# Cross-attention and a gated feed-forward on one core: reordered mask and output work, a fourth buffer of weights, another placement in SBUF

### Which function is being tuned?

```python
xn = layernorm(x)
scores = einsum('bsgrd,btgd->bgrst', xn, ctx) / 4 + mask        # 32 heads, 64 context rows
x = x + einsum('bgrst,btgd->bsgrd', softmax(scores), ctx)
xf = layernorm(x).reshape(-1, 512)
g = xf @ (w1 * w1_scale).T                                       # 512 -> 1792
u = xf @ (w3 * w3_scale).T
x = x + (silu(g) * u) @ (w2 * w2_scale).T                        # 1792 -> 512
```

### What was edited?

The first sequence: GpSimd takes the first power of the norm ahead of its mask operation, four of the token masks of the second half stand together, the transposition of row maxima of the second half moves ahead of the shift of the first, and VectorE instead of TensorE fills two of the four banks of the second half with masks. The buffer `e` of exponentials has four parts instead of three, so that waits on it go back one octet further. Spread and subtraction, one function before, are two with slots of their own, and the octets of the first pass and some norms stand one slot later. The first gate half of each pass multiplies all high parts first, and waits for the low part of the input only then. Output steps: the last step of a pass (but for the last pass) now runs its own output and the one before it as well, and the first two steps of the next pass have none. The tensors are allocated in another order, and small ones come last.

```diff
+EXPS = 4
-OCTET_AT = {OCTS * b + o: [5, SLOTS + 1, 2 * SLOTS + 1][b - 1] + 7 * o ...}
+OCTET_AT = {OCTS * b + o: [6, SLOTS + 1, 2 * SLOTS + 1][b - 1] + 7 * o ...}
+SPREAD = {at + 2: q for q, at in OCTET_AT.items()}
+SUBTRACT = {at + 2 + ((at + 2) % 3 == 1): q for q, at in OCTET_AT.items()}
-NORM_AT = {(1, 0): (None, 4), (1, 1): (34, 38), (2, 0): (35, 41), ...
+NORM_AT = {(1, 0): (None, 4), (1, 1): (35, 40), (2, 0): (36, 41), ...
...
+        maxs = sb("maxs", [P, 32])
+        max2 = sb("max2", [P, 2, 32])
+        ident = sb("ident", [P, P])
+        mask_split = sb("mask_split", [P, S], F32R)
         xs = sb("xs", [P, OCTS, B * S])
         kt = sb("kt", [P, B, GROUPS * HALVES, 32])
+        xn_hi = sb("xn_hi", [P, 2, OCTS, S], F32R)
+        xn_lo = sb("xn_lo", [P, 2, OCTS, S], F32R)
+        w_hi = sb("w_hi", [P, RING, 3, OCTS, P], F32R)
+        w_lo = sb("w_lo", [P, RING, 3, OCTS, P], F32R)
+        w_raw = sb("w_raw", [P, 3, RAW, OCTS, P])
+        h_hi = sb("h_hi", [P, H_BUFS, S], F32R)
+        h_lo = sb("h_lo", [P, H_BUFS, S], F32R)
         vp = sb("vp", [P, B, OCTS, 32])
...
             def hidden_half(n, kind):
-                if kind == 0 and n % CHUNKS == 0:
+                first = kind == 0 and n % CHUNKS == 0
+                if first:
                     pe.wait_ge(xn_hi_done, 2 * (b + 1))
-                    pe.wait_ge(xn_lo_done, 2 * (b + 1))
...
-                    last = pe.matmul(dst, w_hi[...], xn_lo[...], ...)
+                    if not first:
+                        last = pe.matmul(dst, w_hi[...], xn_lo[...], ...)
+                if first:
+                    pe.wait_ge(xn_lo_done, 2 * (b + 1))
+                    for o in range(OCTS):
+                        last = pe.matmul(dst, w_hi[...], xn_lo[...], ...)
...
-                if n >= LAG:
+                if n % CHUNKS >= LAG:
                     output_step(n - LAG)
+                if n % CHUNKS == CHUNKS - 1 and n < STEPS - 1:
+                    for m in range(n - LAG + 1, n + 1):
+                        output_step(m)
...
+            def spread(q):
+                shifted = e[:, q % EXPS, :, :]
+                dve.wait_ge(v_done, q - EXPS + 1)
+                link(dve.transpose(shifted..., maxs[...]...))
             def subtract(q):
-                shifted = e[:, q % 3, :, :]
-                dve.wait_ge(v_done, q - 2)
-                link(dve.transpose(shifted..., maxs[...]...))
+                shifted = e[:, q % EXPS, :, :]
                 dve.tensor_tensor(shifted, s_ps[:, :, 0:S], shifted, ALU.subtract).then_inc(m_done, 1)
...
+            dve.tensor_scalar(f_ps[:, 0:2, :]..., mask_sums[:, TILE:2 * TILE]..., 1.0, None,
+                              ALU.mult).then_inc(masks_half, 1)
...
-                if (j, i) == (1, 1):
-                    act.wait_ge(v_done, 1)
...
+            root_of(0)
+            pool.wait_ge(ln_root, 1)
             pool.wait_ge(const_act, 1)
             pool.tensor_tensor(mask_split[T:P, :], ...).then_inc(mask_done, 1)
             pool.wait_ge(mask_done, 1)
-            for k in range(2):
-                root_of(k)
+            root_of(1)
```

More of the change, by code:

```diff
@@ L92, in nt @@
     return 4 * b + 2 * which + j
-OCTET_AT = {OCTS * b + o: [5, SLOTS + 1, 2 * SLOTS + 1][b - 1] + 7 * o for b in range(1, B) for o in range(OCTS)}
+OCTET_AT = {OCTS * b + o: [6, SLOTS + 1, 2 * SLOTS + 1][b - 1] + 7 * o for b in range(1, B) for o in range(OCTS)}
 MASKED = [q for q in OCTET_AT if q >= 2 * OCTS and q % OCTS]
 SCORE = {at: q for q, at in OCTET_AT.items()}
+SPREAD = {at + 2: q for q, at in OCTET_AT.items()}
+SUBTRACT = {at + 2 + ((at + 2) % 3 == 1): q for q, at in OCTET_AT.items()}
 WEIGHT = {at + 4: q for q, at in OCTET_AT.items()}
 VALUE = {at + 5: q for q, at in OCTET_AT.items()}
-NORM_AT = {(1, 0): (None, 4), (1, 1): (34, 38), (2, 0): (35, 41), (2, 1): (SLOTS + 30, SLOTS + 35),
+NORM_AT = {(1, 0): (None, 4), (1, 1): (35, 40), (2, 0): (36, 41), (2, 1): (SLOTS + 30, SLOTS + 35),
            (3, 0): (SLOTS + 32, SLOTS + 38), (3, 1): (2 * SLOTS + 30, 2 * SLOTS + 35)}
@@ L119, in sem @@
             return ctx.enter_context(nc.semaphore(name))
+        maxs = sb("maxs", [P, 32])
+        max2 = sb("max2", [P, 2, 32])
+        ident = sb("ident", [P, P])
+        mask_split = sb("mask_split", [P, S], F32R)
         xs = sb("xs", [P, OCTS, B * S])
         kt = sb("kt", [P, B, GROUPS * HALVES, 32])
+        xn_hi = sb("xn_hi", [P, 2, OCTS, S], F32R)
[5 more added lines that the diff above has]
+        h_lo = sb("h_lo", [P, H_BUFS, S], F32R)
         vp = sb("vp", [P, B, OCTS, 32])
-        mask_split = sb("mask_split", [P, S], F32R)
         sel_p = sb("sel_p", [P, 2, HALVES, 32], F32R)
-        ident = sb("ident", [P, P])
         pick_top = sb("pick_top", [P, 8])
@@ L143, in build @@
         xn = sb("xn", [P, OCTS, S])
[L144 to L153, removed]
+        att = sb("att", [P, ATTS, S])
+        tops = att[:, 3, :].rearrange("p (j r k z) -> p j r k z", j=2, r=4, k=4)
+        mask_sums = sb("mask_sums", [P, S])
+        e = sb("e", [P, EXPS, 4, S])
         mask_raw = e[:, 1, 0, :]
@@ L160, in build @@
         rows = sb("rows", [P, S])
-        att = sb("att", [P, ATTS, S])
         scl = sb("scl", [P, CHUNKS, 3, OCTS])
-        w_raw = sb("w_raw", [P, 3, RAW, OCTS, P])
-        w_hi = sb("w_hi", [P, RING, 3, OCTS, P], F32R)
-        w_lo = sb("w_lo", [P, RING, 3, OCTS, P], F32R)
         top_sel = e[:, 2, 0:2, :].rearrange("p r s -> p (r s)").rearrange("p (z t) -> p z t", t=T)
@@ L173, in build @@
         zeros = h[:, :, :].rearrange("p k s -> p (k s)").bitcast(mybir.dt.bfloat16)[:, 0:BLOCK]
-        h_hi = sb("h_hi", [P, H_BUFS, S], F32R)
-        h_lo = sb("h_lo", [P, H_BUFS, S], F32R)
         s_ps = ctx.enter_context(nc.psum_tensor("s_ps", [P, 4, BLOCK], F32))
@@ L197, in build @@
         sums_done = sem("sums_done")
+        masks_half = sem("masks_half")
         mask_done = sem("mask_done")
@@ L242, in half_exp @@
         def half_exp(j, i):
-            return FOURS[j][:, :, i * S:(i + 1) * S], e[:, (2 * j + i) % 3, :, :]
+            return FOURS[j][:, :, i * S:(i + 1) * S], e[:, 2 * j + i, :, :]
         def half_out(j):
@@ L252, in t_bank @@
             if b == 0:
-                return f_ps[:, 2 + j, :]
+                return f_ps[:, 2 + j, :] if turned or which == 0 else s_ps[:, 2 + j, :]
             if (b, which) == (1, 0) and turned:
@@ L385, in half_masks, with half_rows @@
                           skip_group_check=True)
+            def half_rows(j):
+                if j == 0:
+                    pe.wait_ge(top_max, 1)
+                    half_masks(0, 0)
+                    half_masks(0, 1)
+                pe.wait_ge(top_max, 2 + j)
+                pe.transpose(FOURS[j][:, 3, 0:P], tops[:, j, :, :, :].rearrange("p r k z -> p (r k z)"), ident[:, :]).then_inc(top_turned, 1)
             def half_scores(j):
@@ L391, in half_scores @@
                 at = slice(j * TILE, (j + 1) * TILE)
[L392 to L402, removed]
+                half_masks(j, 2)
+                pe.wait_ge(rows_done, j + 1)
+                half_masks(j, 3)
+                if j == 1:
+                    pe.wait_ge(masks_half, 1)
                 for o in range(OCTS):
@@ L445, in sum_turn_input @@
                 for o in range(OCTS):
-                    last = pe.matmul(t_bank(0, 1, j)[:, o * P:(o + 1) * P], xs[:, o, tokens(0, j)], ident[:, :],
+                    last = pe.matmul(t_bank(0, 1, j, True)[:, o * P:(o + 1) * P], xs[:, o, tokens(0, j)], ident[:, :],
                                      start=(o == 0), stop=False, skip_group_check=True)
@@ L452, in sum_turn_attention @@
                 for o in range(OCTS):
-                    last = pe.matmul(t_bank(0, 1, j)[:, o * P:(o + 1) * P], att[:, o, j * TILE:(j + 1) * TILE], ident[:, :],
+                    last = pe.matmul(t_bank(0, 1, j, True)[:, o * P:(o + 1) * P], att[:, o, j * TILE:(j + 1) * TILE], ident[:, :],
                                      start=False, stop=(o == OCTS - 1), skip_group_check=True)
@@ L483, in values @@
                     pe.matmul(dst[32 * r:32 * r + 32, S:2 * S], ones_p[:, :, :].rearrange("p w d -> p (w d)"),
-                              e[:, q % 3, r, :], start=True, stop=True)
+                              e[:, q % EXPS, r, :], start=True, stop=True)
                 for r in range(4):
-                    last = pe.matmul(dst[32 * r:32 * r + 32, 0:S], vp[:, b, o, :], e[:, q % 3, r, :], start=True, stop=True)
+                    last = pe.matmul(dst[32 * r:32 * r + 32, 0:S], vp[:, b, o, :], e[:, q % EXPS, r, :], start=True, stop=True)
                 last.then_inc(v_done, 1)
@@ L516, in hidden_half @@
                     pe.matmul(dst, w_lo[:, ring, kind, o, :], xn_hi[:, b % 2, o, :], start=False, stop=False)
-                    last = pe.matmul(dst, w_hi[:, ring, kind, o, :], xn_lo[:, b % 2, o, :], start=False, stop=(o == OCTS - 1))
+                    if not first:
```

(66 more changed lines are left out.)

### What does the profiler show before the change?

The page is one execution under the profiler, slowest core; times in us unless marked ns, Lnnn a source line. Parts: engine busy times, 40 slices in busy tenths (PEclk is TensorE's granted clock), DMA queues, the critical chain, the costliest instruction groups (busy, mean ns, idle before and its releaser), DMA issues.

```text
span 326.1 us, 7455 instructions
## 1 busy us (share of the span) xinstructions
PE 312.1 (96%) x2807; PEld 285.9 (88%) x2807; DVE 196.9 (60%) x397; ACT 191.5 (59%) x533; POOL 183.2 (56%) x226
## 2 busy tenths in 40 slices
PE   7899888999999799999999999999999999999995
PEld 3577777988889798998999998998999999999995
DVE  3648768876969456767866556867865232332232
ACT  2585798888796225658664415657665215666630
POOL 3576897596967611455548611455558413556640
PEclk9999999999999999999999999999999999999999
DMA  5827264657442301122131301122132202233002
GB/s 135 277 37 227 65 168 111 176 159 193 142 139 73 123 2 64 34 88 65 45 97 41 123 2 64 34 77 60 63 96 80 83 2 98 73 89 96 2 0 66
DMA packets 30674, 29.14 MB, mean 89 GB/s; under 512 B 12976, under 2 KB 19504, under 8 KB 30640
## 3 DMA queue, kind: packets, MB, share of 16 engines
q1 hardware_dynamic: 29552, 28.54, 30.0%
q10 hardware_dynamic: 1088, 0.13, 0.3%
HBM read 26.56 MB, written 2.10 MB: 88 GB/s over the span
## 4 chain that ended last, share of the span: by engine, by line
PE 76%; DVE 12%; ACT 6%; issue 3%; DMA 1%; POOL 1%; SPq 1%; DVEq 0%; POOLq 0%; ACTq 0%
PE f_ps L515 14%; PE f_ps L516 13%; PE f_ps L517 13%; PE f_ps L534 7%; PE f_ps L535 7%; PE f_ps L536 7%; ACT w_raw L836 3%; PE s_ps L471 2%; PE s_ps L483 2%; DVE max L664 2%; DVE e L676 2%; PE s_ps L486 1%; PE s_ps L350 1%; PE s_ps L359 1%; DMA e<-mask_dram 1%
## 5 line engine op out<-in xcount | busy, mean ns | idle before, releaser
L515 PE MATMUL f_ps<-xn_hi,w_hi 128*128 128x256 f32 x448 | 128.8, 287 | 4.2 <-issue 2.6
L516 PE MATMUL f_ps<-xn_hi,w_lo 128*128 128x256 f32 x448 | 126.5, 282 | 0.0
L517 PE MATMUL f_ps<-xn_lo,w_hi 128*128 128x256 f32 x448 | 126.5, 282 | 0.0
L966 POOL TENSOR_TENSOR w_lo<-w_raw,w_hi 128x512 fp32r<-128x512 f32 x78 | 100.3, 1292 | 35.6 <-DVE w_hi L717 35.5
L836 ACT ACTIVATE w_raw<-w_raw,scl 128x128 f32<-128x128 f32 x344 | 107.2, 390 | 1.4 <-DMA w_raw<-w_dram 1.4
L515 PEld LDWEIGHTS f_ps<-xn_hi,w_hi 128*128 128x128 f32 x448 | 84.8, 189 | 11.5 <-issue 10.5
L516 PEld LDWEIGHTS f_ps<-xn_hi,w_lo 128*128 128x128 f32 x448 | 84.3, 188 | 0.0
L517 PEld LDWEIGHTS f_ps<-xn_lo,w_hi 128*128 128x128 f32 x448 | 84.1, 188 | 0.0
L998 POOL TENSOR_TENSOR h_lo<-h,h_hi 128x256 fp32r<-128x256 f32 x56 | 41.3, 737 | 66.6 <-ACT h_hi L873 64.3
L694 DVE SCALAR_TENSOR_TENSOR tg<-th,f_ps 128x256 f32<-128x256 f32 x56 | 23.5, 419 | 73.9 <-ACT th L864 73.9
L534 PE MATMUL f_ps<-h_hi,w_hi 128*128 128x256 f32 x224 | 64.2, 287 | 0.0
(11 more groups left out here) (129 smaller groups left out, 313.4 us busy)
## 6 DMA issues: line engine op xcount, KB each, us to landing
w_raw<-w_dram SPq DMA_DIRECT2D x87, 256.0 KB, 2.7
xs<-xr_dram SPq DMA_DIRECT2D x8, 256.0 KB, 4.1
out_dram<-xs SPq DMA_DIRECT2D x8, 256.0 KB, 2.2
kt<-kd_dram SPq DMA_DIRECT2D x28, 32.0 KB, 2.6
vp<-vd_dram SPq DMA_DIRECT2D x16, 16.0 KB, 2.5
e<-sel_dram SPq DMA_DIRECT2D x2, 64.0 KB, 2.7
kt<-kd_dram ACTq DMA_DIRECT2D x4, 32.0 KB, 3.1
e<-mask_dram SPq DMA_DIRECT2D x1, 128.0 KB, 3.9
```

Of the source, the lines that this page charges most:

```text
L515: pe.matmul(dst, w_hi[:, ring, kind, o, :], xn_hi[:, b % 2, o, :], start=(o == 0), stop=False)
L516: pe.matmul(dst, w_lo[:, ring, kind, o, :], xn_hi[:, b % 2, o, :], start=False, stop=False)
L517: last = pe.matmul(dst, w_hi[:, ring, kind, o, :], xn_lo[:, b % 2, o, :], start=False, stop=(o == OCTS - 1))
L966: pool.tensor_tensor(w_lo[:, slot, kind, :, :], w_raw[:, kind, k % RAW, :, :], w_hi[:, slot, kind, :, :].bitcast(F32), ALU.subtract).then_ ...
```

### How long did it take before?

| what | us |
|---|---|
| median of 3 runs | 328.07 (327.55 to 328.49) |
| the profiled execution | 328.14 |
| its span | 326.1 |
| PE busy | 312.1 (96%) |
| DVE, ACT, POOL busy | 196.9, 191.5, 183.2 |

### Did it help?

Change in run time: +2.3%.

The changed kernel takes 335.92 us (334.13 to 336.08, 4 runs) against 327.87 us (327.55 to 328.49) for the kernel before, measured with it: a ratio of 1.0233, 95% interval 1.0216 to 1.0251. The profiled execution took 336.07 us with a span of 334.3 us, 8.2 us over the span before.

What follows compares the result with a forecast made beforehand. The prediction took TensorE to set the time from about 50 us on. It took 328.07 us, less about 5 us won, plus 3.5 us lost at the second and third pass starts: 326.6 us, range 321.5 to 330.5.

Steps and rivals of the forecast that it cites:

- TensorE bounds the kernel beyond 50 us: From about 50 us on TensorE sets the time; only its idle time and work ahead of the first step can be won.
- A stall at the starts of the second and the third pass: VectorE's chain to the gate outlasts TensorE's remaining products: some 2.3 us, twice, less earlier hidden work; counted as 3.5 us lost.
- The placement: Tensors at multiples of 1 KB: priced at nothing, since every 256-column product takes 0.12 us whichever operand it reads.
- the fourth buffer: Start of second and third pass: it loosens the octets that follow, a reason for counting the stalls as 3.5 us.
- the gain of 5 us: Early edits together: about 0.7 us, about 1 us and 3.5 us won, together about 5 us.
- First power ahead of the mask: First power of the norm no longer stands behind the 0.73 us mask operation on GpSimd: about 0.7 us won.
- Masks filled by VectorE and the freed exponential: Half masks by VectorE and an exponential no longer waiting for the first one's buffer: about 1 us won.
- High products first: High product ahead of the low one; with later octets and earlier spread it meets part of the waits, 3.5 us together.
- The other waits: TensorE waits of 1.4 us for the hidden product and 1.0 us for normalised rows, partly won within the 3.5 us.
- The unexplained waits at the end of the first pass: Among 2.6 us of unexplained TensorE waits, to be met in part within the 3.5 us counted as won.
- The strongest way to a slower kernel: ScalarE and GpSimd, dequantising between 40 and 50 us, swallow the early gain; both pass starts pay 2.3 us: 330.5 us.

### Why was the prediction wrong?

**The main cause.** The change takes the last two output steps of a pass out of the first two steps of the next pass and runs them ahead of it. Those 24 products were what TensorE did while VectorE went through the first octet of scores (eight heads) of the next sequence. The VectorE chain (2.4 us of maxima, 1.25 us of spread, 1.22 us of subtraction, then the gate) is as long as before, 4.8 us to the gate, but only 2.9 us of products are left beside it. TensorE waits 2.35 us at the start of the second pass and as long at the third, and part of the waits is followed by some 3 us at half clock. With this edit alone put into the kernel before, the time rises from 328.46 to 335.10 us; with it alone taken out of the changed kernel, the time is 328.79 us.

**By size.** The prediction was 328.07 - 5 + 3.5 us, 1.5 us less than before; the changed kernel has a span 8.2 us longer. Of the 9.7 us between them the gain makes the largest part, 4.9 us: 5 us were booked, and 0.1 us is left (a lead of 0.6 us, less 0.5 us lost again at the end of the first pass). The clock, which had no term, makes 3.2 us, and the stalls, booked at 3.5 us and measured at 5.2 us, make 1.7 us. The parts are worked out below.

**Steps that held.** TensorE bounds the kernel beyond 50 us (busy 39.77 of 40 us between 120 and 160 us before). A stall at the starts of the second and the third pass was foreseen with its cause and its size: 4.8 us of work on VectorE and 0.4 us for the gate against 2.9 us of products, so 2.3 us, against 2.35 us measured. The placement was priced at nothing, and alone it gives a ratio of 0.9998.

**The loss was sized wrongly, first by an offset that does not exist.** The two stalls, 4.6 us, were booked as 3.5 us, because the fourth buffer, of exponentials, was to loosen the octets that follow. But TensorE is busy almost without a break behind each stall, so there is no slack that could give the time back: the distance to the kernel before stays at 5.6 us from 134 to 195 us, and at 8.2 to 8.3 us from the second octet of the third pass to the end. The wait itself is 2.35 us, and by the starts of the same products in both kernels each stall costs about 2.6 us.

**Second, the clock was left out.** The prediction had no term for it; the kernel before shows 1.00 in every stretch and has no wait over 1.7 us between steps. After waits of 2.35 and 2.5 us the granted clock fell to 0.50, the 1.2 GHz level, for some 3 us, and each such stretch cost 1.5 to 1.7 us. The profiled execution of the changed kernel had two. The Trainium skill, "TensorE: Matmul & The Clock Gate", section "Part 1: The HAM clock gate (the "warmup" mystery)", says that "the default state is throttled, and activity releases the throttle". By that rule a stall is paid for twice, once as idle time and once in clock; the trace agrees behind two of its three waits above 2.3 us, with a granted clock of 0.50, and shows none behind the third.

**Third, the gain of 5 us was mostly not there.** None of the early edits was run alone, so the shares below are read from the two traces by the starts of equal work. The gains were:

- First power ahead of the mask: 0.7 us expected. The first half of the normalised rows does start 0.9 us earlier (8.48 against 9.37 us), but the second half waits for its own root, which now stands behind the mask, and starts at 9.98 against 10.10 us. About 0.1 us is left.
- Masks filled by VectorE and the freed exponential: 1 us expected, about 0.5 us measured. The first sums of exponentials start at 21.53 against 21.69 us, and the turn of the next sequence's rows at 28.89 against 29.52 us, 0.6 us ahead with what came before.
- High products first: a share of the 3.5 us of waits. Here it seems to have paid: the wait of 0.59 us ahead of the first hidden half went, and the lead grew from 0.6 to 1.4 us.
- The other waits: those for the normalised rows and the hidden product, 2.4 us together, did vanish, but others took their place in the first pass: for normalised token rows (0.7 us), the exponential (0.4 and 0.3 us), the gate (0.4 us) and the residual on GpSimd (0.4 us). The lead was 1.6 us at 61 us, 0.8 us at 74 us and 0.6 us at output step 10 (103.90 against 103.28 us).
- The unexplained waits at the end of the first pass: they were booked as something to win, and grew from 2.0 us (1.7 and 0.3 us) to one of 2.5 us. It was no riddle of the profile: GpSimd did the root of the norm of the third sequence, 2.1 us of small operations, ahead of the low part of the up weights that TensorE was waiting for, and the change had moved that norm a slot later. With the norm turned two slots later still, the wait was 0.3 us.

Added up: a lead of 0.6 us, against it 0.5 us for the longer wait near 106 us, 1.7 us of half clock behind it, 2.6 us and 1.5 us (stall and half clock) at the second pass and 2.6 us at the third, gives 8.3 us more; the spans differ by 8.2 us. The strongest way to a slower kernel was named with the right mechanism for the two stalls at the pass starts, but with 330.5 us as its time. By its own terms, no gain and 2.3 us twice, it comes to 328.07 + 4.6 = 332.7 us, which is outside the range that was given. What is then still missing is the half clock and the third place, the end of the first pass.

Without the catching up, and with that norm out of the way of the weights, the changed kernel takes 326.38 us, 1.5 us less than before (ratio 0.9964, 0.9950 to 0.9978). Not all of this belongs to the change: the kernel before has a wait behind the same norm, and was not run with the norm moved. With the norm where the change has it and no catching up, the profiled execution, at full clock, has a span of 325.6 us against 326.1 us. The rest of the change so gains some 0.5 us at most, no more than the spread between executions of the kernel before (spans of 325.8 to 326.8 us). The half clock goes with the wait: without the catching up but with the 2.5 us wait in place, seven of ten executions had a mean clock of 0.991 to 0.995; with that wait cut to 0.3 us as well, none of five was under 0.998.

How the half clock picks its wait is open. Waits of 2.35 to 2.5 us were followed by it in some places and executions and not in others. One wait was cut from 2.5 to 0.3 us, but no run took it through the lengths between or moved it in time.

### What carries over to other kernels?

Work that a bounding engine has in arrears is also its filler: before it is brought forward, look at what the other engines do in the place that it leaves, and compare the length of their chain with the products that remain there. On an engine that is busy everywhere else, a stall can't be set off against slack later, and on TensorE it can be paid for again in clock. A wait that the profile puts down to nothing is worth tracing through the queue of the engine that makes the last operand, as small operations in the wrong order there may be all of it.

### What did the runs show of the hardware that was not expected?

- A wait of 2.35 to 2.5 us in an otherwise full TensorE can be followed by some 3 us at a granted clock of 0.50, where a 256-column product starts every 0.21 us instead of every 0.12 us. One such stretch costs about 1.6 us of span (325.3 to 325.6 against 326.9 to 327.5 us for the same kernel). The wait of 1.7 us in the kernel before was not followed by it in the profile, and none of its 13 executions there had a mean clock under 0.998.
- The half clock does not begin with the idle time: through the waits themselves 1.00 is granted, and the fall came 0.1 us after TensorE was at work again in one place (108.9 us) and 1.5 us after in the other (129.4 us).
- Whether it comes differs between executions of one kernel: by their mean clock it came in seven of ten with one wait of 2.5 us. This makes the spread of such a kernel wide, 327.21 to 331.00 us, where the kernel before stayed within 327.75 to 328.83 us on the same chip.
- Half clock can turn up behind another wait when one is removed: with the wait at 106 us cut to 0.3 us in the changed kernel, the profiled execution still had two such stretches, the second now behind the third pass's wait, and two of the four executions had a mean clock of 0.990.
